# A limit of three scatters in flight, and VectorE's work of a second half placed between the rests of the parts

## The chip, the core and the metric

One core of a Trainium2 chip runs the whole program in one launch. The metric is the device time of that launch in microseconds (us), the median of several runs. The engines are TensorE (PE), VectorE (DVE), ScalarE (ACT), GpSimd (POOL) and SyncE (SP, which here issues most DMAs); each runs its own list of instructions in order, and they meet at semaphores.

## What is computed

A Macaron block on x of shape (2, 1024, 128), that is 2048 tokens of width 128: a mixture-of-experts FFN, attention, and the same FFN again.

```python
def _L0_attn_ref(x, W_qkv_v, W_qkv_u, W_o_v, W_o_u):
    qkv = x @ W_qkv_v.T @ W_qkv_u.T                       # rank 32; 16 heads of 8
    scores = jnp.einsum('bhtd,bhsd->bhts', q, k) * scale
    attn = jax.nn.softmax(scores.astype(jnp.float32), axis=-1)
    y = jnp.einsum('bhts,bhsd->bhtd', attn, v)
    return y @ W_o_v.T @ W_o_u.T

def _L0_ffn_ref(x, ...):                                  # H = 128, I = 256, E = 32
    shared_out = silu(x @ sg) * (x @ su) @ sd
    topk_ids = argmax(x @ gate_w); scores = sigmoid(max(x @ gate_w))
    sorted_x = (x * scores)[argsort(topk_ids)]
    routed = silu(ragged(sorted_x, rg)) * ragged(sorted_x, ru); routed = ragged(routed, rd)
    return shared_out + routed[inverse order]

x = x + 0.5 * _L0_ffn_ref(_layernorm(x), ...)
x = x + _L0_attn_ref(_layernorm(x), ...)
x = x + 0.5 * _L0_ffn_ref(_layernorm(x), ...)             # the same weights
```

## The kernel before

The 2048 tokens are 16 tiles of 128, in four quads of four tiles; a sequence is half of them, two quads. The residual `xres`, the normalized rows `xn` and their transpose `xnT` stay in SBUF.

**An FFN** (`ffn(n)`, n = 0 and 1) finds each token's expert and from it a slot in a list of 64-row pages kept in HBM (`rows_dram`, L166). GpSimd waits for `slots_ready` at every fourth tile and scatters the tile's 128 rows of 132 float32 (66 KB) with one indirect DMA (L535 to L542); the next one is issued as soon as the instruction before is through, and all of them count on one semaphore, `scattered`. SyncE waits at L400 until all 16 have landed and then loads two pages per turn into `xe` (L408). There are 32 turns: transpose, gate and up projection, SiLU, product, transpose, down projection, and a scatter of the results by token into `y_dram` (GpSimd, L549). A turn's first load must have landed before TensorE's first transpose (L1352). In the first FFN, 12 MB of experts' weights are being loaded by SyncE's queue while the scatters run (L391 to L396), and GpSimd clears the stacks behind its scatters (`clear_stacks`, L524); SyncE also blanks the second FFN's list in that FFN's turns (`clear`, L403). In the second FFN the slots of the first three quads are computed during attention's last unit, and their 12 scatters are issued then; the last four follow when the last quad's slots are there.

At the end of an FFN SyncE reads `y_dram` back in four loads, one per quad, into `y_back` (L423), and VectorE adds half of it to the residual (L857).

**The start of attention** is an order written out by hand on each engine. VectorE (L1091): `normalize(1, 0, 2)` for quads 0 and 1 (additions L857, statistics L825 and L828, the inverse deviation by twelve small dependent operations, rows L846), the last shared-expert addition (L891), then four rests (L1098 to L1102), then the copies of the values (L1108), then `normalize(1, 2, 4)` for quads 2 and 3. `after(ins)` makes VectorE wait for its own instruction. Each q or k projection of 512 columns (TensorE, L1434) is cut into three bf16 parts: ScalarE takes the first (L731), VectorE the rest (L1101, which also waits for `part2_sb` of two projections before), ScalarE the second (L738), GpSimd the third (L591). SyncE stores the parts (L432, L437), waits until the first four projections' parts have landed (L469), loads stacks 0 and 1 with twelve DMAs each (L450, L452), then stores the other four's parts. TensorE's list is: transposes and projections of the first sequence, values, transposes of the second sequence (they wait for `xn_ready` and `xn_act_ready`), its projections, then the scores for the row maxima (L1482), of which the first waits for stack 0 (L1480). VectorE's row maxima (L1118) read these; the units of attention come behind 24 of them.

Of the kernel before, what the change touches and what calls it, by code (L numbers as in the profile page):

```python
# [9 lines left out]
ALU = mybir.AluOpType  # L10
# [5 lines left out]
TILES = 16  # L16
# [10 lines left out]
BLANKS = 4  # L27
BATCH_TILES = TILES // 2
NOWHERE = 4 * TOKENS
EPS = 1e-5  # L30


# [115 lines left out]
def build(nc, x_in, w_qkv_v, w_qkv_ut, w_o_v, w_o_ut, gate_w, sh_gate, sh_up, sh_down, r_gate, r_up, r_down, out):  # L148
# [9 lines left out]
    with ExitStack() as ctx:  # L158
        def sb(name, shape, dt=F32):
            return ctx.enter_context(nc.sbuf_tensor(name, shape, dt))  # L160

        def sem(name):
            return ctx.enter_context(nc.semaphore(name))
# [22 lines left out]
        xres = sb("xres", [P, TILES, P])  # L186
        xn = sb("xn", [P, TILES, ROW])
# [68 lines left out]
        y_back = [y_part(3 * (g // 2))[:, g % 2 * BANK:(g % 2 + 1) * BANK].rearrange("p (t h) -> p t h", h=P) for g in range(QUADS)]  # L256
# [26 lines left out]
        out_ready = sem("out_ready")  # L283
# [10 lines left out]
        eid_row = sem("eid_row")  # L294
        woff_ready = sem("woff_ready")
        slots_ready = sem("slots_ready")
        scattered = sem("scattered")
        shg_ps = sem("shg_ps")
        shsilu_sb = sem("shsilu_sb")
        shh_sb = sem("shh_sb")  # L300
# [1 line left out]
        shy_added = sem("shy_added")  # L302
# [13 lines left out]
        y_loaded = [sem(f"y_loaded{g}") for g in range(QUADS)]  # L316
# [31 lines left out]
        quad = lambda g: slice(4 * g, 4 * g + 4)  # L348
# [28 lines left out]
        def _(sp):  # L377
# [19 lines left out]

            def ffn(n):

                sp.wait_ge(scattered, 16 * TILES * (n + 1))  # L400

                def clear(j):
                    sp.dma_start(rows_dram[1][bass.ds(j * P, P), :], empty_row[:, :]).then_inc(prefilled[1], 16)  # L403

                def load(j, r):
                    at_least(sp, xeT_ps, n * TURNS + j - 3)
                    at_least(sp, ids_done, n * TURNS + j - 3)
                    sp.dma_start(xe[r][:, :], rows_dram[n].rearrange("(s q) r -> s q r", s=2)[:, bass.ds(j * PAGE, PAGE), :]).then_inc(xe_loaded[r], 16)  # L408

                for r in range(4):  # L410
                    load(r, r)
                if n == 0:
                    for r in range(4):
                        clear(r)
                with sp.Fori(1, TURNS // 4) as k:
                    for r in range(4):
                        load(4 * k + r, r)
                        if n == 0:
                            clear(4 * k + r)
                for i in range(4):  # L420
                    sp.wait_ge(y_stored[i], ring_signals(n + 1, i, i))
                for g in range(QUADS):
                    sp.dma_start(y_back[g], quad_rows(y_dram[n], g)).then_inc(y_loaded[g], 16)  # L423
# [72 lines left out]
        def _(pool):  # L496
# [35 lines left out]
            def ffn(n):  # L532

                pool.wait_ge(prefilled[n], 16 * (1, TURNS)[n])
                for t in range(TILES):  # L535
                    if t % 4 == 0:
                        pool.wait_ge(slots_ready, n * QUADS + t // 4 + 1)
                        if n == 0:
                            pool.wait_ge(rows_weighed, t // 8 + 1)
                    nc.gpsimd.indirect_dma_start(  # L540
                        rows_dram[n], bass.IndirectOffsetOnAxis(slot_i[:, t:t + 1].bitcast(U32), 0),
                        xn[:, t, :], None).then_inc(scattered, 16)  # L542
                if n == 0:
                    clear_stacks()

                def store(j, r):
                    pool.wait_ge(y_done, n * TURNS + j + 1)
                    pool.sem_inc(stores_begun, 1)
                    nc.gpsimd.indirect_dma_start(  # L549
                        y_dram[n], bass.IndirectOffsetOnAxis(slot_token[:, r:r + 1].bitcast(U32), 0),  # L550
                        yb[r % 4][:, :], None, bounds_check=TOKENS - 1, oob_is_err=False).then_inc(y_stored[r % 4], 16)

                with pool.Fori(0, TURNS // 8) as k:
                    for r in range(8):
                        store(8 * k + r, r)
# [253 lines left out]
        def _(dve):  # L809
            own = Tally(dve_own)  # L810

            def after(ins):
                dve.wait_ge(dve_own, own.done(ins))
# [8 lines left out]
            def statistics(first, last):  # L822

                for t in range(4 * first, 4 * last):
                    ins = nc.vector.bn_stats(stats[:, t, :], xres[:, t, :])  # L825
                after(ins)
                for t in range(4 * first, 4 * last):
                    ins = nc.vector.bn_aggr(mv[:, t, :], stats[:, t, :])  # L828
                after(ins)
# [20 lines left out]
            def normalize(use, first=0, last=QUADS):  # L850

                if use:
                    for g in range(first, last):
                        x = xres[:, quad(g), :]
                        dve.wait_ge(y_loaded[g], 16 * ((use + 1) // 2))
                        dve.wait_ge(shy_added, 2 * (use - 1) + g + 1)
                        ins = nc.vector.scalar_tensor_tensor(out=x, in0=y_back[g], scalar=0.5, in1=x,  # L857
                                                             op0=ALU.mult, op1=ALU.add)
                        if use == 3:
                            ins.then_inc(out_ready, 1)  # L860
                    if use == 3:
                        return
                    after(ins)
                    statistics(first, last)
                else:
                    input_statistics(first, last)
                scaled_rows(first, last)

            def input_statistics(first, last):
                for g in range(first, last):  # L870
# [3 lines left out]
            def scaled_rows(first, last):  # L874
                inverse_std(first, last)

                tiles = slice(4 * first, 4 * last)
                nc.vector.scalar_tensor_tensor(out=shift[:, tiles], in0=mv[:, tiles, 0], scalar=-1.0, in1=rstd[:, tiles],
                                               op0=ALU.mult, op1=ALU.mult).then_inc(rstd_ready, 1)
                for g in range(first, last):  # L880
                    rows(g, 3)
# [209 lines left out]
            def attention():  # L1091
# [3 lines left out]
                for q in range(SH_AHEAD[0], QUADS):  # L1095
                    sh_add(0, q)

                for i in range(4):  # L1098
                    dve.wait_ge(part0_sb, i + 1)
                    at_least(dve, part2_sb, i - 1)  # L1100
                    nc.vector.tensor_tensor(rest_sb[i % 2], bank[4 + i % 4][:, :], part_sb[i % 4][:, 0, :],  # L1101
                                            ALU.subtract).then_inc(rest_ready, 1)  # L1102
                dve.wait_ge(stacks_cleared, 1)
                for i in range(2):
                    dve.wait_ge(v_ps, i + 1)
                    src = values_src(i)
                    for g in range(HEADS // GH):
                        ins = nc.vector.tensor_copy(values_dst(i, g), src[:, g])  # L1108
                    ins.then_inc(v_sb, 1)
                normalize(1, 2, 4)  # L1110

                def row_max(j):

# [496 lines left out]
```

## Time and profile before

| | us |
|---|---|
| median of 3 runs | 625.29 |
| lowest and highest run | 623.42, 626.84 |
| the profiled execution | 626.68 |
| its span in the trace | 624.9 |

| engine | busy, us | share of the span |
|---|---|---|
| TensorE matmul | 543.3 | 87% |
| VectorE | 463.6 | 74% |
| ScalarE | 386.5 | 62% |
| GpSimd | 148.3 | 24% |

The trace gives, for one execution, every instruction's start and duration, what ended the idle time before it, and for DMAs the time from issue to landing. "Landing" is counted from the start of the issuing instruction until the last increment of its semaphore. A row of a timeline is: start in us, duration in us (from the first start to the last end where it ends in x and a count), engine, line, operation, output and input tiles, and in brackets the engine's idle time before it and what ended that. A row of the chain is: start, us, and what carried the chain. A row of the windows is: the stretch, its length, the busy time of TensorE's matmuls, TensorE's weight loads, VectorE, ScalarE and GpSimd (instructions in brackets), then the granted clock, the mean busy share of the 16 DMA engines, and GB/s. Row labels such as L540 are lines of the kernel before. The granted clock is the share of TensorE's full 2.4 GHz: 1.00 is that, 0.50 is 1.2 GHz. The chain that ended last is followed back from the last instruction, step by step to what released it.

### The profile page before, as it was taken

What the parts mean: (1) busy time and instruction counts of PE and PEld (TensorE: products, weight loads), DVE (VectorE), ACT (ScalarE), POOL (GpSimd) and SP (SyncE); (2) the same over time, 40 slices, a digit from 0 to 9 for tenths busy, and PEclk for the clock granted to TensorE, in tenths of its full rate; (3) what the DMA queues carried; (4) which work ended last, traced back from release to release, by engine and by line L of the source; (5) the groups of instructions that cost most, each with busy time, mean ns of one, the idle gap of its engine ahead of it and who ended that gap; (6) DMA issues with size and microseconds to landing.
All of it is one profiled execution on the core that took longest, in us unless ns stands there. A gap on an engine that the chain in (4) does not pass through costs nothing.

```text
span 624.9 us, 13827 instructions
## 1 busy us (share of the span) xinstructions
PE 543.3 (87%) x4594; PEld 211.8 (34%) x4594; DVE 463.6 (74%) x869; ACT 386.5 (62%) x831; POOL 148.3 (24%) x238
## 2 busy tenths in 40 slices
PE   3884999944689999999999999999999988699991
PEld 3551444522231222222222222222224445434440
DVE  5861444456579899999999999999996778444442
ACT  2521344313513899999999999999997864134440
POOL 2275344524500000000000000000000015225452
PEclk9996999987755999999999999999999999999996
DMA  8995222122341000101001010000000001111114
GB/s 269 350 365 178 77 87 84 49 75 101 111 141 51 2 4 1 53 2 34 23 1 53 3 49 7 4 1 2 2 3 2 2 10 44 35 40 55 51 39 145
DMA packets 39280, 40.70 MB, mean 65 GB/s; under 512 B 5193, under 2 KB 33502, under 8 KB 39216
## 3 DMA queue, kind: packets, MB, share of 16 engines
q1 hardware_dynamic: 36144, 35.58, 18.1%
q0 software_dynamic: 3072, 4.28, 2.1%
q8 instruction: 38, 0.62, 0.4%
q14 instruction: 26, 0.21, 0.1%
HBM read 26.85 MB, written 14.88 MB: 67 GB/s over the span
## 4 chain that ended last, share of the span: by engine, by line
PE 71%; DVE 12%; DMA 7%; issue 4%; ACT 3%; POOL 2%; SPq 0%; POOLq 0%; ACTq 0%; DVEq 0%
PE bank L1505 22%; PE pair L1482 19%; PE pair L1366 8%; PE bank L1383 5%; DVE rowmax L1118 4%; DMA xe<-rows 3%; PE pair L1375 3%; PE pair L1202 2%; PE bank L1354 2%; POOL rows L540 1%; ACT oT L791 1%; PE bank L1274 1%; PE bank L1494 1%; PE bank L1515 1%; PE bank L1434 1%
## 5 line engine op out<-in xcount | busy, mean ns | idle before, releaser
L1118 DVE TENSOR_REDUCE rowmax<-pair 128x1 f32<-128x1024 f32 x256 | 294.6, 1216 | 15.6 <-PE pair L1482 15.5
L778 ACT ACTIVATE arena<-bank 128x512 f32<-128x512 f32 x500 | 271.1, 597 | 30.6 <-PE bank L1494 23.5
L1482 PE MATMUL pair<-k_stack,q_stack 48*128 48x512 bf16 x512 | 162.7, 403 | 11.0 <-DVE rowmax L1118 10.1
L1505 PE MATMUL bank<-arena 128*32 128x256 f32 x2048 | 161.3, 393 | 3.1 <-ACT oT L791 0.7
L1494 PE MATMUL bank<-q_stack,k_stack 51*128 51x512 bf16 x500 | 152.2, 386 | 0.4 <-ACT arena L778 0.4
L1064 DVE TENSOR_TENSOR arena<-pair,arena 128x256 f32<-128x256 f32 x64 | 39.6, 619 | 74.5 <-ACT arena L685 64.8
L549 POOL DMA_INDIRECT y<-yb,slot_token x64 | 62.9, 983 | 87.3 <-ACT yb L690 83.6
L1505 PEld LDWEIGHTS bank<-arena 128*32 128x32 f32 x2048 | 43.4, 108 | 98.5 <-issue 63.5
L1366 PE MATMUL pair<-w_exp,xeT 128*64 x128 | 69.0, 622 | 0.4 <-ACT xeT L680 0.4
L1368 PE MATMUL pair<-w_exp,xeT 128*64 128x512 f32 x128 | 69.1, 622 | 0.0
L1482 PEld LDWEIGHTS pair<-k_stack,q_stack 48*128 48x128 bf16 x512 | 28.4, 95 | 117.7 <-DVE rowmax L1118 83.7
L540 POOL DMA_INDIRECT rows<-xn,slot_i x32 | 31.0, 968 | 71.1 <-DVE slot_i L982 62.3
L690 ACT ACTIVATE yb<-bank 128x128 f32<-128x128 f32 x64 | 17.8, 278 | 48.5 <-PE bank L1385 48.5
L685 ACT ACTIVATE arena<-pair 128x256 f32<-128x256 f32 x64 | 24.6, 384 | 31.6 <-PE pair L1368 31.4
L1383 PE MATMUL bank<-w_exp,arena 128*64 x256 | 41.6, 285 | 0.3 <-DVE arena L1057 0.3
L1385 PE MATMUL bank<-w_exp,arena 128*64 128x128 f32 x256 | 41.7, 285 | 0.0
L567 POOL COPY arena<-v_all 128x288 f32<-128x288 f32 x16 | 8.1, 510 | 128.7 <-PE bank L1505 128.7
L576 POOL TENSOR_TENSOR mpart<-zeros,rowmax 128x16 bf16<-128x16 f32 x16 | 3.6, 223 | 146.0 <-DVE rowmax L1118 146.0
L1494 PEld LDWEIGHTS bank<-q_stack,k_stack 51*128 51x128 bf16 x500 | 30.1, 94 | 11.8 <-ACT arena L778 5.5
L1202 PE MATMUL pair<-identf,xn 128*128 128x128 f32 x48 | 10.3, 372 | 27.3 <-DVE xn L846 20.8
L680 ACT ACTIVATE xeT<-bank 128x128 f32<-128x128 f32 x64 | 17.3, 273 | 20.7 <-PE bank L1354 20.2
L1354 PE MATMUL bank<-identf,xe 128*128 128x128 f32 x64 | 19.5, 307 | 12.2 <-DMA xe<-rows 10.3
(197 smaller groups left out, 582.7 us busy)
## 6 DMA issues: line engine op xcount, KB each, us to landing
xe<-rows SPq DMA_DIRECT2D x64, 66.0 KB
w_exp<-in_r_gate SPq DMA_DIRECT2D x4, 1024.0 KB, 12.7
w_exp<-in_r_up SPq DMA_DIRECT2D x4, 1024.0 KB, 13.5
w_exp<-in_r_down SPq DMA_DIRECT2D x4, 1024.0 KB, 13.2
rows<-q_stack SPq DMA_DIRECT2D x1, 2112.0 KB, 8.6
rows<-empty_row SPq DMA_DIRECT2D x32, 66.0 KB
q_stack<-y SPq DMA_DIRECT2D x8, 256.0 KB, 3.6
q_parts<-arena SPq DMA_DIRECT2D x12, 128.0 KB, 2.1
```

The source lines that it names most:

```text
L540: nc.gpsimd.indirect_dma_start(rows_dram[n], bass.IndirectOffsetOnAxis(slot_i[:, t:t + 1].bitcast(U32), 0), xn[:, t, :], None).then_inc(sc ...
L549: nc.gpsimd.indirect_dma_start(y_dram[n], bass.IndirectOffsetOnAxis(slot_token[:, r:r + 1].bitcast(U32), 0), yb[r % 4][:, :], None, bounds ...
L778: nc.scalar.activation(prob[c % 2 * GH + head_of(u, c, k)], ring_bank("score", STEPS * u + i), ACT.Exp, scale=SCALE).then_inc(prob_ready, 1)
L1064: nc.vector.tensor_tensor(h_sb[r % 2].rearrange("p (c i) -> p i c", c=2), by_pair(bank[r % 2][:, INNER:2 * INNER]), by_pair(silu_sb[r % 2] ...
L1118: nc.vector.tensor_reduce(rowmax[u % 2][:, m:m + 1], pair[j % 2][:, :], AX_X, ALU.max).then_inc(smax_read, 1)
L1366: nc.tensor.matmul(bank[r % 2][0:PAGE, :], xeT[r % 2][:, 0:PAGE], w_exp[:, bass.ds(e, 2 * INNER)], start=True, stop=True)
L1368: nc.tensor.matmul(bank[r % 2][PAGE:P, :], xeT[r % 2][:, PAGE:P], w_exp[:, j * WROW:j * WROW + 2 * INNER], start=True, stop=True).then_inc ...
L1383: nc.tensor.matmul(bank[(4, 7)[r % 2]][0:PAGE, 0:P], hT_sb[r % 2][:, c * P:c * P + PAGE], w_exp[:, bass.ds(e + at, P)], start=(c == 0), st ...
L1385: ins = nc.tensor.matmul(bank[(4, 7)[r % 2]][PAGE:P, 0:P], hT_sb[r % 2][:, c * P + PAGE:(c + 1) * P], w_exp[:, j * WROW + at:j * WROW + at ...
L1482: ins = nc.tensor.matmul(pair[j % 2][:, part * BANK:(part + 1) * BANK], q_stack[r][rows, half, l, t * P:(t + 1) * P], k_stack[r][rows, l, ...
L1494: nc.tensor.matmul(ring_bank("score", i), k_stack[r][rows, l, c * P:(c + 1) * P], q_stack[r][rows, half, l, :], start=True, stop=True).the ...
L1505: ins = nc.tensor.matmul(bank[6][32 * h:32 * (h + 1), cols], v_grp[u % 2][:, c, h, :], prob[c % 2 * GH + h][:, cols], start=(c == 0 and w ...
```

## The change

The semaphore `scattered` becomes three, used in turn by the scatters of both FFNs. Ahead of scatter number m (counted over both FFNs, from 0) GpSimd waits, from the fourth on, until scatter m - 3 has landed. SyncE's wait for all scatters becomes three waits with the same meaning.

In attention, `normalize(1, 2, 4)` is taken apart. The addition and the statistics of quad 2 stand ahead of rest 0; the addition of quad 3 between rests 0 and 1; its statistics between rests 1 and 2; the inverse deviation and the rows of both quads behind rest 3; the copies of the values come after them. `add_back` is the loop of additions out of `normalize`, unchanged.

```diff
--- before.py
+++ after.py
@@ -27,6 +27,7 @@
 BLANKS = 4
 BATCH_TILES = TILES // 2
 NOWHERE = 4 * TOKENS
+IN_FLIGHT = 3
 EPS = 1e-5
 
 
@@ -294,7 +295,7 @@
         eid_row = sem("eid_row")
         woff_ready = sem("woff_ready")
         slots_ready = sem("slots_ready")
-        scattered = sem("scattered")
+        scattered = [sem(f"scattered{i}") for i in range(IN_FLIGHT)]
         shg_ps = sem("shg_ps")
         shsilu_sb = sem("shsilu_sb")
         shh_sb = sem("shh_sb")
@@ -397,7 +398,8 @@
 
             def ffn(n):
 
-                sp.wait_ge(scattered, 16 * TILES * (n + 1))
+                for i in range(IN_FLIGHT):
+                    sp.wait_ge(scattered[i], 16 * len(range(i, TILES * (n + 1), IN_FLIGHT)))
 
                 def clear(j):
                     sp.dma_start(rows_dram[1][bass.ds(j * P, P), :], empty_row[:, :]).then_inc(prefilled[1], 16)
@@ -537,9 +539,12 @@
                         pool.wait_ge(slots_ready, n * QUADS + t // 4 + 1)
                         if n == 0:
                             pool.wait_ge(rows_weighed, t // 8 + 1)
+                    use, ring = divmod(n * TILES + t, IN_FLIGHT)
+                    if use:
+                        pool.wait_ge(scattered[ring], 16 * use)
                     nc.gpsimd.indirect_dma_start(
                         rows_dram[n], bass.IndirectOffsetOnAxis(slot_i[:, t:t + 1].bitcast(U32), 0),
-                        xn[:, t, :], None).then_inc(scattered, 16)
+                        xn[:, t, :], None).then_inc(scattered[ring], 16)
                 if n == 0:
                     clear_stacks()
 
@@ -850,14 +855,7 @@
             def normalize(use, first=0, last=QUADS):
 
                 if use:
-                    for g in range(first, last):
-                        x = xres[:, quad(g), :]
-                        dve.wait_ge(y_loaded[g], 16 * ((use + 1) // 2))
-                        dve.wait_ge(shy_added, 2 * (use - 1) + g + 1)
-                        ins = nc.vector.scalar_tensor_tensor(out=x, in0=y_back[g], scalar=0.5, in1=x,
-                                                             op0=ALU.mult, op1=ALU.add)
-                        if use == 3:
-                            ins.then_inc(out_ready, 1)
+                    ins = add_back(use, first, last)
                     if use == 3:
                         return
                     after(ins)
@@ -865,6 +863,16 @@
                 else:
                     input_statistics(first, last)
                 scaled_rows(first, last)
+
+            def add_back(use, first, last):
+                for g in range(first, last):
+                    x = xres[:, quad(g), :]
+                    dve.wait_ge(y_loaded[g], 16 * ((use + 1) // 2))
+                    dve.wait_ge(shy_added, 2 * (use - 1) + g + 1)
+                    ins = nc.vector.scalar_tensor_tensor(out=x, in0=y_back[g], scalar=0.5, in1=x, op0=ALU.mult, op1=ALU.add)
+                    if use == 3:
+                        ins.then_inc(out_ready, 1)
+                return ins
 
             def input_statistics(first, last):
                 for g in range(first, last):
@@ -1095,11 +1103,21 @@
                 for q in range(SH_AHEAD[0], QUADS):
                     sh_add(0, q)
 
-                for i in range(4):
+                def part_rest(i):
                     dve.wait_ge(part0_sb, i + 1)
                     at_least(dve, part2_sb, i - 1)
                     nc.vector.tensor_tensor(rest_sb[i % 2], bank[4 + i % 4][:, :], part_sb[i % 4][:, 0, :],
                                             ALU.subtract).then_inc(rest_ready, 1)
+
+                after(add_back(1, 2, 3))
+                statistics(2, 3)
+                part_rest(0)
+                after(add_back(1, 3, 4))
+                part_rest(1)
+                statistics(3, 4)
+                part_rest(2)
+                part_rest(3)
+                scaled_rows(2, 4)
                 dve.wait_ge(stacks_cleared, 1)
                 for i in range(2):
                     dve.wait_ge(v_ps, i + 1)
@@ -1107,7 +1125,6 @@
                     for g in range(HEADS // GH):
                         ins = nc.vector.tensor_copy(values_dst(i, g), src[:, g])
                     ins.then_inc(v_sb, 1)
-                normalize(1, 2, 4)
 
                 def row_max(j):
```

## Rows read from the trace of the kernel before

**Rows 1.** The page's part 4: chain that ended last, shares by engine, whole span.

```profile
PE 71%; DVE 12%; DMA 7%; issue 4%; ACT 3%; POOL 2%; SPq 0%; POOLq 0%; ACTq 0%; DVEq 0%
```

**Rows 2.** Timeline of GpSimd (POOL), 20 to 70 us.

```profile
25.97 1.15 POOL L540 DMA_INDIRECT rows<-xn,slot_i  x1 [21.98 <-DVE slot_i L982]
...
45.12 0.96 POOL L540 DMA_INDIRECT rows<-xn,slot_i  x1 [0.30 <-issue]
...
48.18 7.96 POOL L528 MEMSET k_stack<- 32x1024 int32 x8
```

**Rows 3.** Instructions of L540, 20 to 50 us: landings of its DMAs.

```profile
DMA to landing us min/median/max: 5.5/6.0/6.6
```

**Rows 4.** Busy time by windows, 50 to 54 us.

```profile
50.00:52.00 2.00, 0.00 (x0) 0.00 (x0) 0.00 (x0) 0.00 (x0) 1.89 (x3) 0.89 1.09 355
52.00:54.00 2.00, 0.00 (x0) 0.00 (x0) 0.00 (x0) 0.00 (x0) 1.89 (x3) 0.50 0.40 118
```

**Rows 5.** The chain of work, 20 to 60 us.

```profile
45.12 5.54 DMA rows<-xn,slot_i
...
51.42 5.05 DMA xe<-rows
```

**Rows 6.** Busy time by windows, 62 to 124 us.

```profile
62.00:124.00 62.00, 60.69 (x460) 29.22 (x456) 28.79 (x93) 24.88 (x88) 28.27 (x29) 1.00 0.26 75
```

**Rows 7.** Timeline of VectorE (DVE), 124 to 168 us.

```profile
144.52 0.69 DVE L1101 TENSOR_TENSOR arena<-bank,arena 128x512 f32<-128x512 f32 x1 [3.56 <-ACT arena L731]
145.38 0.69 DVE L1101 TENSOR_TENSOR arena<-bank,arena 128x512 f32<-128x512 f32 x1 [0.17 <-ACT arena L731]
...
150.60 1.78 DVE L857 SCALAR_TENSOR_TENSOR xres<-q_stack,xres 128x512 f32<-128x512 f32 x2
152.41 1.65 DVE L825 BATCH_NORM_STATS2 stats<-xres 128x6 f32<-128x128 f32 x8
154.09 0.64 DVE L828 BATCH_NORM_AGGREGATE mv<-stats 128x2 f32<-128x6 f32 x8
...
157.27 1.62 DVE L846 TENSOR_SCALAR xn<-xres,mv,rstd 128x128 f32<-128x128 f32 x6
```

**Rows 8.** Timeline of TensorE (PE), 124 to 168 us.

```profile
158.22 1.94 PE L1202 MATMUL pair<-identf,xn 128*128 128x128 f32 x8 [10.01 <-DVE xn L846]
...
165.71 0.61 PE L1482 MATMUL pair<-k_stack,q_stack 48*128 48x512 bf16 x4
```

**Rows 9.** The chain, 124 to 204 us: the first row maxima.

```profile
166.36 8.09 DVE rowmax L1118 x7
```

**Rows 10.** Timeline of VectorE, 530 to 533 us.

```profile
531.55 0.16 DVE L982 TENSOR_TENSOR slot_i<-slot_f,first_slot 128x4 int32<-128x4 f32 x1
```

**Rows 11.** Timeline of GpSimd, 500 to 560 us.

```profile
531.99 0.96 POOL L540 DMA_INDIRECT rows<-xn,slot_i  x1 [4.57 <-DVE slot_i L982]
```

**Rows 12.** Instructions of L540, 25.9 to 27.4 us: first landing.

```profile
DMA to landing us min/median/max: 6.0/6.0/6.0
```

**Rows 13.** Instructions of L540, 500 to 531 us: landings, second FFN.

```profile
DMA to landing us min/median/max: 2.3/2.3/3.3
```

**Rows 14.** Timeline of TensorE, 540 to 556 us.

```profile
545.25 0.42 PE L1354 MATMUL bank<-identf,xe 128*128 128x128 f32 x2 [1.66 <-DVE xres L891]
```

**Rows 15.** Timeline of GpSimd, 124 to 168 us.

```profile
148.73 2.27 POOL L591 TENSOR_TENSOR arena<-arena 128x512 bf16<-128x512 f32 x2 [0.42 <-ACT arena L738]
```

**Rows 16.** Timeline of SyncE (SP, the DMA queue), 124 to 205 us.

```profile
151.10 1.18 SPq L432 DMA_DIRECT2D k_parts<-arena  x2
155.13 0.77 SPq L450 DMA_DIRECT2D q_stack<-q_parts  x1
...
162.25 0.29 SPq L452 DMA_DIRECT2D k_stack<-k_parts  x1
```

**Rows 17.** Instructions of L437 (q parts), 147 to 152 us: landings.

```profile
DMA to landing us min/median/max: 2.1/2.1/2.2
```

**Rows 18.** Instructions of L432 (k parts), 147 to 153 us: landings.

```profile
DMA to landing us min/median/max: 2.8/3.1/3.3
```

## The prediction

> **What bounds the kernel now.** I read the chain of work that ended last first, for the whole and then for the two places that the change touches, then the timelines of the engines in these places, then the landings. For the whole, TensorE carries 71% of the chain and DMA 7% [rows 1]: what counts is whether TensorE starts a stage later or sooner, not how busy another engine is. The reader is to see three stages.
>
> First FFN: GpSimd issues the 16 scatters of rows without a break, the first at 25.97 us, the last at 45.12 [rows 2], so (45.12 - 25.97) / 15 = 1.28 us apart. They land 5.5 to 6.6 us after their start, 6.0 at the median [rows 3], so that 6.0 / 1.28 = 4.7 are under way. In that time the DMA engines are full with the experts' weights: share 1.09 in 50 to 52 us, and 0.40 in the two us after it [rows 4]. The chain runs over the last scatter's landing (45.12 + 5.54 = 50.66) and the first loads of rows (to 56.47) [rows 5]. TensorE has nothing to do meanwhile; from 62 to 124 us it is busy 60.69 of 62.00 [rows 6]. So a delay of the last landing is a delay of all 32 turns and of what follows; no slack stands behind it.
>
> Start of attention: VectorE waits 3.56 us for the first part of q (to 144.52), then does the rests, the values and the second half's additions, statistics and rows up to 158.9 [rows 7]; TensorE stands for 10.01 us up to 158.22, works to 165.7 and then begins the row maxima at 165.71 without a wait [rows 8]. From there VectorE's row maxima are the chain [rows 9].
>
> Second FFN: its first 12 scatters have DVE's work and attention's last unit beside them, its last four start at 531.99.
>
> **Part 1, three under way, first FFN.** Scatter t now waits for the landing of t - 3. A wait that ends costs up to the next scatter's start about what it costs in the second FFN: the slots are written at 531.55 + 0.16 = 531.71 [rows 10] and the scatter starts at 531.99 [rows 11], 0.28 us. A round of three thus takes max(3 x 1.28, landing + 0.28). With 6.0 it is 6.28 instead of 3.84. Is 6.0 a matter of how many are under way? The very first scatter had none ahead of it and took 6.0 as well [rows 12]; so I take the landing as independent of the limit. Starts: t = 0, 3, 6, 9, 12 at 25.97, 32.25, 38.53, 44.81, 51.09. The other two chains run 1.28 and 2.56 us behind, so t = 13 starts near 52.4. By then the weights are through. Of 16 scatters four (0.27 MB, at 350 GB/s 0.8 us) have moved behind the full stretch [rows 4], so it ends near 51.2 instead of 52. After that a scatter lands as in the second FFN, 2.3 us, 3.3 at most [rows 13]. So t = 12 lands by 54, t = 14 starts at 53.7 and t = 15 at 55.0, held by the issue interval alone; it lands at 57.4, with 2.3 to 2.5 us. That is 57.4 - 50.7 = +6.7 us. Bounds: with landings of 5.5 (the lowest of rows 3) a round is 5.78, t = 12 starts at 49.1, t = 15 about 53.5 and lands near 56, +5.3; with 6.6 throughout (round 6.9), t = 12 starts at 53.5, t = 15 at 57.5, +9.2. Value 6.7, since the median of 16 is 6.0.
>
> What is queued behind the waits: on GpSimd the clearing of the stacks (memsets from 46.08, the last eight of 7.96 us to 56.1 [rows 2]) moves to about 56 to 66, 3 us into the turns. GpSimd's next work is the first page's store, in the fourth turn; 32 turns fill some 68 us, so that is 6 us or more into the turns: covered by 3 us, and without that cover it would cost what it overlaps. Who waits: SyncE for all 16 landings (three waits where one was, two more of some 0.03 us: 0.1 us), then TensorE and VectorE for the loaded rows. The loads themselves took 5.05 us [rows 5] and keep that: taking less is possible as the weights are out of their way (up to 1 us, the low side). TensorE now stands longer before the turns; it was granted 0.50 in 52 to 54 us already [rows 4] and 1.00 from 62 [rows 6], so the first turns run at half level before and after, and I move that stretch with them; an estimate of +-1 us stays for where it ends.
>
> The Trainium skill ("DMA: Bandwidth & Descriptors", section on the anatomy of one DMA) gives a DMA from GpSimd about 2.0 us plus bytes / 436 GB/s; for 66 KB this is an estimate of 2.15 us. By that figure alone three under way would never bind, and part 1 would be 0. The trace agrees with it in the quiet second FFN (2.3 us) and contradicts it beside the weights (6.0 us); the measurement decides.
>
> **Part 1, second FFN.** Landings of 2.3 to 3.3 us [rows 13] are below 3.84 - 0.28 = 3.56, so t - 3 has always landed when t is due. The extra waits cost GpSimd's queue some 0.03 us each; of the last four that is 0.1 us, and TensorE takes the first loaded rows at 545.25 after 1.66 us of waiting for a shared-expert addition of VectorE [rows 14], which covers it. The loads are issued from 538 us and take some 5: about 1.5 us of cover, without which it would cost the 0.1. Zero.
>
> **Part 2, additions and statistics between the rests.** Nothing is added but the order: two additions (1.78 for both [rows 7]), statistics (1.65 + 0.64), then twelve small operations (from 154.09 + 0.64 = 154.73 to 157.27) and the rows. Addition 2 and its statistics, 0.85 + 0.83 + 0.32 + two steps = 2.1 us, fit into the 3.56 us for which VectorE stood; q_stack's y rows were loaded long before. The first rest stays at 144.52. Addition 3 comes ahead of rest 1: 145.38 [rows 7] becomes about 145.97 (+0.6). Statistics 3 (1.2 us) come ahead of rest 2, which then starts near 147.9. Behind it are ScalarE's second part and GpSimd's third part of 1.14 us; GpSimd's last two ran from 148.73 to 151.00 [rows 15], now to 151.65. SyncE begins the k parts at 151.10, right behind the q parts, and the last of them at about 151.7 (151.10 + half of 1.18) [rows 16]: it is held by its own issues, so +0.05 us only. Then rests end at 149.3, the twelve small operations (2.5 us) end at 151.8, and TensorE can transpose from about 152.6, 5.6 us earlier. The values' copies (1.66 us) move behind, to 155.1, before TensorE needs their banks.
>
> Where the 5.6 us go: TensorE ends its projections near 160.2, but the first row maximum needs the first stack, and SyncE issues its twelve loads from 155.13 on; the twelfth is the one at 162.25 [rows 16]. The trace has no landing for them. Bounds from the nearest: q part stores land in 2.1 us [rows 17], k part stores in up to 3.3 [rows 18]: 164.35 to 165.55, against 165.71 now. Gain 0.2 to 1.4 us; middle 0.75. What is late next is the stack, not VectorE. TensorE will have stood for some 5 us before the first row maximum and may be at half level: two matmul pairs then cost about 0.3 us more, once, as the row maxima (8.09 us for seven, 1.16 each [rows 9]) hide the rest. Part 2: -0.5 us, from -1.4 to +0.7 (0.6 of late parts not covered by SyncE, and 0.3).
>
> **Sum.** +6.7 + 0.1 - 0.5 = +6.3 us. The profiled execution took 626.68 us (span 624.9, 1.8 around it): 633.0. The median of the runs is 625.29, 1.4 lower; I forecast against it: 631.5 us.
>
> **The rivals.**
> 1. The limit does not bind, because landings shorten when fewer are under way: with 3.5 us or less (the point from which it decides) a round stays 3.84. For it: 4.7 were under way, and a queue of scatters served one per 1.28 us would look like this. Against it: the first scatter, alone, took 6.0. Part 1 is then 0, the sum -0.5 to -1.4: 624.8 us, not slower. Chance 0.07. The fixed cost in "DMA: Bandwidth & Descriptors" of the Trainium skill leads to this same case.
> 2. They shorten in part, to 4.5 to 5 us: rounds of about 5, t = 12 at 46 to 47, t = 15 at 51, landing at 54 to 55: +3.5 to +4.5, with part 2 629 us. For and against as above, and that the first rows' loads may come quicker. Chance 0.13.
> 3. The stacks are no bound and attention begins the full 5.6 us earlier: 631.5 - 5.1 = 626.4. Against: the stack's twelve issues take 7.4 us of SyncE's time behind the stores. Chance 0.04.
> 4. Part 2 turns into a loss: the late rests reach SyncE's stores, and the stack lands 0.6 later at 3.3 us: +0.4, with half level +0.7; 632.7. Or the clock returns later in the first turns, +1. Chance 0.10.
> The forecast itself has 0.66.
>
> **How the numbers follow.** Forecast 631.5, the likeliest. Its own range, from part 1's 5.3 and the extremes of part 2, is 629.3 to 634. To 8 in 10: 628.2 to 634.0 takes in rival 2 and rival 4, and leaves out 1, 3 and the upper bound of 6.6 us per landing. Half a per cent, about what a measurement of this kernel can tell from no change, is 3.1 us: up to 628.4 is "same". Rivals 1 and 3 and the low end of 2 make 0.12 of same; faster needs both rival 1 and the full 5.6 us, 0.02; slower 0.86.
>
> **What would show each step.** In the profile after: GpSimd's scatters of the first FFN in threes with gaps (idle until a DMA lands) of about 2.4 us per round, the last one starting near 55, its landing near 57, the first gate matmul near 63 instead of 57; the second FFN's scatters still 1.27 apart. In attention (shifted by 6 to 7): VectorE idle of some 1.5 us ahead of the first rest, transposes about 5.6 us earlier in relation to the first rest, a new wait of the first row-max matmul for the stack's DMA of 4 to 5 us. It is wrong if the landings under the limit are below 5 us, or if the row maxima start over 2 us earlier or any later in relation to the first rest.

## The result, and the profile after

| | median, us | lowest to highest | runs |
|---|---|---|---|
| before | 625.43 | 622.84 to 626.84 | 10 |
| changed | 633.35 | 631.17 to 634.93 | 10 |

The ratio is 1.0128, with a 95% interval of 1.0106 to 1.0149: 7.9 us slower. The forecast was 631.5 us, in 628.2 to 634.0.

The profiled execution of the changed kernel took 631.50 us (span 629.8), 1.9 below its median; that of before took 626.68, 1.3 above its own. So the two traces are only 4.8 us apart. They are compared place by place below, and times are compared by the medians.

GpSimd's timeline in the first FFN, which answers to [rows 2] (columns as there):

```profile
25.89 1.15 POOL L545 DMA_INDIRECT rows<-xn,slot_i  x1 [21.90 <-DVE slot_i L990]
...
28.61 0.96 POOL L545 DMA_INDIRECT rows<-xn,slot_i  x1 [0.30 <-issue]
32.37 1.06 POOL L545 DMA_INDIRECT rows<-xn,slot_i  x1 [2.80 <-DMA rows<-xn,slot_i]
...
38.86 0.96 POOL L545 DMA_INDIRECT rows<-xn,slot_i  x1 [2.15 <-DMA rows<-xn,slot_i]
...
42.30 0.96 POOL L545 DMA_INDIRECT rows<-xn,slot_i  x1 [1.03 <-DMA rows<-xn,slot_i]
44.98 0.96 POOL L545 DMA_INDIRECT rows<-xn,slot_i  x1 [1.73 <-DMA rows<-xn,slot_i]
...
51.44 0.96 POOL L545 DMA_INDIRECT rows<-xn,slot_i  x1 [1.77 <-DMA rows<-xn,slot_i]
...
55.52 0.96 POOL L545 DMA_INDIRECT rows<-xn,slot_i  x1 [0.30 <-issue]
...
58.57 7.97 POOL L530 MEMSET k_stack<- 32x1024 int32 x8
73.64 1.00 POOL L554 DMA_INDIRECT y<-yb,slot_token  x1 [7.10 <-ACT yb L695]
```

The scatters come in threes, each round begins when a DMA has landed, and rounds start at 25.89, 32.37, 38.86, 44.98 and 51.44: 6.4 us a round at the mean. The threes are loose: inside a round GpSimd also waits for landings, as the 1.03 us ahead of 42.30 show. The last scatter starts at 55.52 instead of 45.12. Behind it the memsets end at 66.5, and the first store of results starts at 73.64 after 7.10 us of standing idle: that cover held. The chain of work in the same stretch, against [rows 5]:

```profile
28.61 6.83 DMA rows<-xn,slot_i
...
42.30 6.15 DMA rows<-xn,slot_i
...
48.71 5.28 DMA rows<-xn,slot_i
...
55.52 2.28 DMA rows<-xn,slot_i
...
58.56 5.05 DMA xe<-rows
```

Where the chain of before went through GpSimd's issues, it now goes through landings. The last ends at 55.52 + 2.28 = 57.80 (50.66 before), and the load behind it takes 5.05 us as before. The landings of the first twelve and of the last four, against [rows 3]:

```profile
DMA to landing us min/median/max: 5.3/6.0/6.8
DMA to landing us min/median/max: 2.3/2.3/2.8
```

Attention's start: VectorE's timeline against [rows 7], GpSimd's against [rows 15], TensorE's against [rows 8], SyncE's against [rows 16].

```profile
150.42 0.69 DVE L1109 TENSOR_TENSOR arena<-bank,arena 128x512 f32<-128x512 f32 x1 [1.44 <-ACT arena L736]
151.03 0.68 DVE L872 SCALAR_TENSOR_TENSOR xres<-q_stack,xres 128x512 f32<-128x512 f32 x1
151.74 0.69 DVE L1109 TENSOR_TENSOR arena<-bank,arena 128x512 f32<-128x512 f32 x1
...
155.24 1.03 DVE L841 TENSOR_SCALAR seed<-var 128x8 int32<-128x8 int32 x1
156.31 1.08 DVE L842 TENSOR_SCALAR rstd<-seed 128x8 int32<-128x8 int32 x1
```

```profile
155.09 2.26 POOL L596 TENSOR_TENSOR arena<-arena 128x512 bf16<-128x512 f32 x2 [0.76 <-ACT arena L743]
```

```profile
160.26 1.94 PE L1219 MATMUL pair<-identf,xn 128*128 128x128 f32 x8 [6.21 <-DVE xn L851]
...
170.66 0.61 PE L1499 MATMUL pair<-k_stack,q_stack 48*128 48x512 bf16 x4 [2.86 <-DMA k_stack<-k_parts]
```

```profile
157.00 1.17 SPq L434 DMA_DIRECT2D k_parts<-arena  x2
161.02 0.77 SPq L452 DMA_DIRECT2D q_stack<-q_parts  x1
...
168.15 0.29 SPq L454 DMA_DIRECT2D k_stack<-k_parts  x1
```

TensorE's transposes start 160.26 - 150.42 = 9.84 us after the first rest, 13.70 before. But its first row-max matmul has a wait that was not there before: 2.86 us for the stack's DMA. It starts 20.24 us after the first rest, 21.19 before: of 3.9 us only 0.95 arrive. Two of VectorE's small operations (L841, L842) took 1.03 and 1.08 us, where their like took 0.17 before. GpSimd's last two subtractions ran beside them, from 155.09 to 157.35 us.

Read from these timelines, with one more place each from the same views, in us:

| | before | changed |
|---|---|---|
| last scatter starts | 45.12 | 55.52 |
| first gate matmul | 56.92 | 64.05 |
| first rest | 144.52 | 150.42 |
| first row-max matmul | 165.71 | 170.66 |
| span | 624.9 | 629.8 |

### The profile page after: what moved, and what is told of

Read it like the earlier page. It is cut to its first block, busy times and chain, and to the rows that moved or that the text cites. A ratio compares the mean times of both kernels' runs of the same rounds, so it can differ in the third digit from the quotient of the medians.

```text
span 629.8 us, 13834 instructions
## 1 busy us (share of the span) xinstructions
PE 542.8 (86%) x4594; PEld 211.2 (34%) x4594; DVE 464.8 (74%) x869; ACT 386.5 (61%) x831; POOL 147.6 (23%) x238
## 4 chain that ended last, share of the span: by engine, by line
PE 65%; DVE 12%; DMA 11%; issue 5%; ACT 3%; SPq 2%; POOL 1%; POOLq 0%; ACTq 0%; DVEq 0%
PE bank L1522 22%; PE pair L1499 18%; PE pair L1383 7%; PE bank L1400 5%; DMA xe<-rows 4%; DMA rows<-xn,slot_i 4%; DVE rowmax L1135 4%; PE pair L1392 2%; ACT oT L796 1%; PE bank L1371 1%; PE bank L1511 1%; PE bank L1532 1%; DMA q_stack<-y 1%; PE pair L1227 1%; PE pair L1219 1%
## 5 line engine op out<-in xcount | busy, mean ns | idle before, releaser
L1383 PE MATMUL pair<-w_exp,xeT 128*64 x128 | 68.3, 615 | 0.4 <-ACT xeT L685 0.4
L1385 PE MATMUL pair<-w_exp,xeT 128*64 128x512 f32 x128 | 68.3, 616 | 0.0
```

What stands on the lines that cost most here:

```text
L1383: nc.tensor.matmul(bank[r % 2][0:PAGE, :], xeT[r % 2][:, 0:PAGE], w_exp[:, bass.ds(e, 2 * INNER)], start=True, stop=True)
L1385: nc.tensor.matmul(bank[r % 2][PAGE:P, :], xeT[r % 2][:, PAGE:P], w_exp[:, j * WROW:j * WROW + 2 * INNER], start=True, stop=True).then_inc ...
```

## The experiments

All are timed against the kernel before on the same chip, whose medians there were 625.79 (first four kernels), 626.11 (the next four) and 626.77 (the last).

**The limit alone.** The kernel before with the three semaphores and the waits, attention as it was:

```diff
+                    use, ring = divmod(n * TILES + t, IN_FLIGHT)
+                    if use:
+                        pool.wait_ge(scattered[ring], 16 * use)
```

> Part 1 alone. Theory (a scatter takes about 6.0 us to land beside the weights, whatever is under way; the delay of the last landing is passed on whole): last landing of the first FFN near 57.8 us as in the changed kernel, time +7 us over the kernel before, 6 to 8.5, all of it in front of the first turn. Rival (the medians' +7.9 us contains a loss from the new order in attention): part 1 alone gives +5 to +6 and the rest is lost in attention.

Measured: 633.84 us against 625.79, ratio 1.0130 (1.0111 to 1.0149), +8.05 us. In its trace the last scatter starts at 55.52 and the first gate matmul at 64.01, as with the whole change, and the first row-max matmul at 172.37, 6.66 us later than before. So the limit alone accounts for the whole loss.

**The new order alone.** The changed kernel with the one semaphore and no waits among the scatters:

```diff
-                    use, ring = divmod(n * TILES + t, IN_FLIGHT)
-                    if use:
-                        pool.wait_ge(scattered[ring], 16 * use)
```

> Part 2 alone. Theory (what is late next is the first stack, at the end of SyncE's twelve loads): the second half's transposes start 4 to 5 us earlier than before, the first row maximum waits for the stack and starts 0.7 to 1.3 us earlier than 165.71 us; time -0.5 to -1.3 us. Rival (the early transposes are what the end needs): -4 us. Rival (late rests and a lower clock at the row maxima): 0 to +1 us.

Measured: 626.11 us against 625.79, ratio 1.0007 (0.9995 to 1.0018), +0.3 us, from -0.3 to +1.1: no difference, at the edge between the theory and its second rival. Its timelines of TensorE and SyncE:

```profile
142.35 5.29 PE L1446 MATMUL bank<-xnT,w_qkv 128*128 128x512 f32 x8
...
155.38 1.94 PE L1214 MATMUL pair<-identf,xn 128*128 128x128 f32 x8 [5.96 <-DVE xn L846]
...
166.32 1.04 PE L1494 MATMUL pair<-k_stack,q_stack 48*128 48x512 bf16 x4 [4.37 <-DMA k_stack<-k_parts]
```

```profile
148.42 3.83 SPq L437 DMA_DIRECT2D q_parts<-arena  x6
...
163.45 0.29 SPq L452 DMA_DIRECT2D k_stack<-k_parts  x1
```

The wait for the stack is there (4.37 us), as the theory has it, and all of the gain goes into it: the transposes start 155.38 - 145.00 = 10.38 us after the first rest (13.70 before), but the row-max matmul starts 166.32 - 145.00 = 21.32 us after it, 0.1 us later than before. The stores of the parts began 148.42 - 145.00 = 3.42 us after the first rest here, 2.70 in the changed kernel's trace (SyncE's first q part at 153.12). TensorE's eight passes of the first projections took 5.29 us here, 4.10 there. The granted clock was 0.75 from 144.0 to 147.5 us here and 1.00 from 149.7 to 152.0 there, so a larger part of them ran at half level. ScalarE's work on the first projection's second part then stands behind a wait for the second projection, 1.07 us here and 0.26 there. The forecast gain of 0.2 to 1.4 us at the stack is thus small enough to be lost to the level of TensorE's clock.

**Four under way.**

```diff
-IN_FLIGHT = 3
+IN_FLIGHT = 4
```

> The changed kernel with four under way instead of three. Theory of a fixed landing: a round of four takes max(4 x 1.27, 6.0 + 0.3) = 6.3 us, one scatter per 1.57 us, t = 12 starts at 25.9 + 3 x 6.3 = 44.8, t = 15 at 48.7 and lands near 54: +3.4 us for part 1 and with part 2 +2.5 us, 1.5 to 3.5. Rival (landings get shorter the fewer are under way, so that three cost what they cost for another reason): no difference to the kernel before, or the same +7 as with three.

Measured: 631.40 us, ratio 1.0088 (1.0069 to 1.0108), +5.6 us. The direction is the theory's, the size was 3 us too small. The chain shows only 0.5 us of that:

```profile
25.89 6.30 DMA rows<-xn,slot_i
32.18 0.02 issue
...
32.98 5.87 DMA rows<-xn,slot_i
...
50.51 4.01 DMA rows<-xn,slot_i
...
55.34 4.99 DMA xe<-rows
```

The landing is 6.30 us, as expected, but from the landing to the next start pass 32.98 - 32.18 = 0.80 us, not 0.28. That is so in each of the rounds of four, whose first scatter also stands behind the wait for its slots (every fourth scatter does). In the changed kernel's chain the same scatter, t = 8, takes from 41.50 to 42.30, the others 0.27; there it falls into one start of four, here into every round. A round is thus 6.95 us (25.89, 32.98, 39.64, 46.73), and the last scatter starts at 50.51 instead of the 48.7 that I had. It lands at 54.52, near the 54 of the forecast, since a landing that late takes 4.01 us only, and the first gate matmul is at 60.78: +3.9 where I had +3.4. The other 2.5 us are not explained by the starts of the scatters. In the trace the turns end 4.8 us later than before (130.05 against 125.27), the first row-max matmul starts 3.7 us later (169.39) and the second FFN's first gate matmul 6.0 us later (552.03 against 546.05), with a half-level stretch in the head of the second FFN between them (below). That this level is what the medians contain is not shown.

**Five under way.**

```diff
-IN_FLIGHT = 3
+IN_FLIGHT = 5
```

> The changed kernel with five under way. Theory: five issues take 5 x 1.27 = 6.35 us, as much as landing + wait (6.3), so the limit hardly binds: last landing within 0.8 us of the kernel before's 50.67, and the time is that of part 2 alone, -1.3 to +0.3 us. Rival (the waits or the three semaphores cost by themselves, in both FFNs): +1 us or more.

Measured: 627.35 us, ratio 1.0031 (1.0016 to 1.0046), +1.6 us. That is outside the theory's range and inside the rival's, but not for the rival's reason. Five issues take 6.35 us, and single landings are longer than the median. The landings, GpSimd's timeline and the chain:

```profile
DMA to landing us min/median/max: 5.6/6.0/7.8
```

```profile
36.64 0.96 POOL L545 DMA_INDIRECT rows<-xn,slot_i  x1 [2.00 <-DMA rows<-xn,slot_i]
```

```profile
47.03 5.57 DMA rows<-xn,slot_i
```

The landing of 7.8 us is that of the third scatter, which starts at 28.61 and lands near 36.4. The eighth (t = 7) waits for it and starts at 36.64, 1.7 us later than an unheld one would. At t = 12 the restart behind two waits (0.8 us, as above) costs 0.3 more. So the last scatter starts at 47.03, 1.9 us late, and the first gate matmul at 58.99, 2.1 us late. A limit costs by the longest landings, not by the median, and the same waits cost nothing measurable where they do not bind (the limit in the second FFN only, below). Limits of 3, 4, 5 and none start the last scatter at 55.52, 50.51, 47.03 and 45.12 and cost 8.0, 5.6, 1.6 and 0 us; those of 4 and 5 were timed with the new order, which by itself measured +0.3 us (-0.3 to +1.1).

**A quiet stretch.** The limit alone, and the last three quarters of the experts' weights are issued when all scatters have landed:

```diff
             for e in range(0, EXPERTS, step):
+                if e == step:
+                    for i in range(IN_FLIGHT):
+                        sp.wait_ge(scattered[i], 16 * len(range(i, TILES, IN_FLIGHT)))
```

> Part 1 alone, with three quarters of the experts' weights issued only when all scatters of the first FFN have landed. Theory (6 us of landing are the weights' doing): once the first quarter is through, scatters land in 2.3 to 2.5 us and start 1.27 us apart although three may be under way; the whole is about 25 to 30 us slower as the weights come late. Rival (the first FFN's scatters are slow for another reason, or the waits cost by themselves): landings stay near 6 us and the starts come in threes.

Measured: 647.78 us in one run, 22 us slower, as the weights come late. The landings and GpSimd's timeline:

```profile
DMA to landing us min/median/max: 2.3/2.3/3.6
```

```profile
29.88 0.96 POOL L548 DMA_INDIRECT rows<-xn,slot_i  x1 [0.30 <-DMA rows<-xn,slot_i]
...
45.17 0.96 POOL L548 DMA_INDIRECT rows<-xn,slot_i  x1 [0.30 <-issue]
```

With the same limit of three, scatters start 1.27 us apart and the last at 45.17, and they land in 2.3 us, 3.6 at most. The mean busy share of the DMA engines is 0.16 from 26 to 46 us, where it was 1.09 from 26 to 50 us in the kernel before. So it is the weights beside them that make a landing 6.0 us and the limit a loss.

**The limit in the second FFN only.**

```diff
-                    if use:
+                    if use and n == 1:
                         pool.wait_ge(scattered[ring], 16 * use)
```

> The limit of three in the second FFN only, attention's order as before. Theory (landings of 2.3 to 3.3 us are there before the next scatter is due, and the first turn waits for VectorE): the second FFN's scatters start 1.27 us apart as before, no change of the time, -0.4 to +0.4 us. Rival (13 to 16 waits of GpSimd and SyncE's three instead of one cost by themselves and stand in the end's way): +0.5 us or more.

Measured: 625.87 us against 626.77, ratio 0.9992 (0.9977 to 1.0007): no difference. The scatters start as before, the last of the twelve at 526.31 (526.46 before), and where a DMA's landing ends a wait, that wait is as long as a usual issue:

```profile
516.20 0.96 POOL L545 DMA_INDIRECT rows<-xn,slot_i  x1 [0.30 <-DMA rows<-xn,slot_i]
```

**Earlier loads of the first stack.** The new order alone, and SyncE no longer waits for the k parts before it loads the q rows of stack 0:

```diff
-                for i in range(4):
-                    sp.wait_ge(parts_stored[i], 16 * part_stores(i))
-                load_stacks(0)
+                for i in range(2):
+                    sp.wait_ge(parts_stored[i], 16 * part_stores(i))
+                load_stacks(0, "q")
+                for i in range(2, 4):
+                    sp.wait_ge(parts_stored[i], 16 * part_stores(i))
+                load_stacks(0, "k")
                 load_stacks(1)
```

> Part 2 alone, and SyncE waits for the two q projections' parts only before it issues the six q loads of the first stack, and for the k parts' before the six k loads. Theory (the stack's twelve issues behind the k parts' landing are what part 2's earlier transposes ran into): the q loads are issued during the k parts' landing, the twelfth load about 2.5 us earlier in relation to the first rest, the first row maximum 3 to 4 us earlier than in the kernel before; time -3 to -4 us against the kernel before. Rival (part 2 gains nothing since VectorE's or ScalarE's work is what is late): 0 to -1 us.

Measured: 623.86 us against 626.11, ratio 0.9964 (0.9946 to 0.9981), -2.3 us (the interval goes from -3.4 to -1.2). SyncE's and TensorE's timelines:

```profile
150.12 1.17 SPq L432 DMA_DIRECT2D k_parts<-arena  x2
151.73 3.97 SPq L451 DMA_DIRECT2D q_stack<-q_parts  x6
155.81 3.76 SPq L454 DMA_DIRECT2D k_stack<-k_parts  x6
```

```profile
153.38 1.94 PE L1219 MATMUL pair<-identf,xn 128*128 128x128 f32 x8 [6.16 <-DVE xn L851]
...
161.76 0.61 PE L1499 MATMUL pair<-k_stack,q_stack 48*128 48x512 bf16 x4 [2.29 <-DMA k_stack<-k_parts]
```

The q loads fill the time in which the k parts land, the row-max matmul starts 161.76 - 143.54 = 18.22 us after the first rest instead of 21.19, 3.0 us earlier, and it still waits 2.29 us for the stack. The stack was what part 2 had run into. The forecast of -3 to -4 was too high: the twelfth load is issued by 159.57, 16.0 us after the first rest, which is 2.0 us earlier than before (162.54 - 144.52 = 18.0) and not 2.5, and the stack, not TensorE, is still what is late.

**The same loads without the new order.** The diff on SyncE's side is the same.

> The kernel before with the same earlier q loads and nothing else. Theory (there the projections on TensorE end last, at 165.7 us, and the stack is there before them): no change, -0.3 to +0.3 us. Rival (the stack was the bound before as well): -1 us or more.

Measured: 626.04 us against 626.11, ratio 1.0004 (0.9991 to 1.0017): no difference. The row-max matmul starts at 165.60 (165.71). Neither of the two changes alone gains anything that the runs can tell, together they gain 2.3 us: first TensorE's projections and then the stack stand at that place, about 1 us apart (the 0.95 us that arrived in the changed kernel).

**The small operations.** The new order with the earlier loads, as two experiments above, and the first three operations of the inverse deviation are put ahead of the last rest:

```diff
                 part_rest(2)
+                first_guess(2, 4)
                 part_rest(3)
-                scaled_rows(2, 4)
+                scaled_rows(2, 4, True)
```

> As q_first_order, and the three first operations of the inverse deviation stand ahead of the last rest, where GpSimd is idle. In the changed kernel two of them took 1.03 and 1.08 us instead of 0.17 beside GpSimd's subtractions. Theory (GpSimd's work holds these VectorE operations back): all three take 0.17 us, the second half's rows come 1 to 1.5 us earlier; the time is then q_first_order's, to 0.5 us less, as the stack is late next. Rival (they are slow for another reason, such as their operands): they are as slow in the new place, no change of the rows' time.

Measured: 622.36 us against 626.11, ratio 0.9944 (0.9922 to 0.9966), -3.8 us by the medians: the fastest kernel of the study. VectorE's and GpSimd's timelines:

```profile
147.82 0.17 DVE L840 TENSOR_SCALAR seed<-var 128x8 int32<-128x8 int32 x1
...
148.84 0.78 DVE L850 SCALAR_TENSOR_TENSOR newton<-rstd 128x8 f32<-128x8 f32 x1
...
149.86 1.01 DVE L852 SCALAR_TENSOR_TENSOR rstd<-newton,rstd 128x8 f32<-128x8 f32 x1
```

```profile
148.44 2.39 POOL L596 TENSOR_TENSOR arena<-arena 128x512 bf16<-128x512 f32 x2 [0.76 <-ACT arena L743]
```

In their new place, ahead of GpSimd's subtraction, the three take 0.16 to 0.17 us; so it isn't their operands. Two others, now beside the subtraction (148.44 to 150.83), take 0.78 and 1.01 in turn, and the last of these ends about when GpSimd's second one does. The Trainium skill ("SBUF — State Buffer", section "SBUF: two separate sides") describes a port pair that VectorE and GpSimd share as an exclusive lock, taken by VectorE operations in a 2-port performance mode, and contended for by those with two SBUF inputs when GpSimd reads SBUF. The trace agrees as far as it goes: operations of two SBUF inputs took 0.78 and 1.01 us, tensor_scalar in the changed kernel 1.03 and 1.08, and each of the held ones ends about when one of GpSimd's subtractions does. In which mode the tensor_scalar ran, no trace shows. The rows gain less than forecast: TensorE's transposes start 153.14 - 143.77 = 9.37 us after the first rest instead of 9.84, 0.5 us earlier and not 1 to 1.5, as the hold passed to later operations. The row-max matmul still starts at 161.75, after 2.41 us of waiting for the stack (161.76 without this edit). What this edit adds to the one above is therefore not shown to be a gain: the intervals of 0.9964 and 0.9944 overlap, and the traces start their row maxima at the same time.

## Why the prediction held, point by point

**The limit binds beside the weights, and a landing does not depend on it: right.** I took 6.0 us from the first scatter, which was alone. The first twelve landed in 5.3 to 6.8 us, 6.0 at the median, with three under way; with four and five the median was 5.9 and 6.0, the longest 7.1 and 7.8. The quiet stretch gave 2.3. Rivals 1 and 2 (shorter landings with fewer under way) are refuted.

**The starts: right, a little early.** Rounds of 6.28 were 6.4, t = 12 at 51.44 (51.09 forecast), t = 15 at 55.52 (55.0), its landing at 57.80 (57.4). The step of three independent chains passed over that a slower landing holds its own chain and that at every fourth scatter the restart takes 0.8 us instead of 0.28.

**No slack behind it: right.** 57.80 - 50.66 = 7.1, first gate matmul 64.05 - 56.92 = 7.1. The first loads did not get quicker (5.05 us in both). The +-1 us for the clock was used: the turns, from the first gate matmul to the first one of attention, took 67.6 us in the changed kernel's trace (to 131.63) and 68.3 before (to 125.27). The half-level stretch reached about 5 us into them before and about 3 in the changed kernel, an estimate from the granted clock of these windows, the first of before and the second of the changed kernel:

```profile
60.00:62.00 2.00, 2.00 (x7) 0.48 (x5) 0.32 (x1) 0.66 (x2) 0.00 (x0) 0.55 0.25 71
```

```profile
66.00:68.00 2.00, 2.00 (x8) 0.58 (x6) 0.61 (x2) 0.75 (x3) 0.54 (x1) 0.69 0.26 66
```

**The second FFN at zero: right**, by its timeline and by the experiment.

**Part 2: the stack is late next, as forecast; the gain of 0.5 us did not come.** The term was -0.5 us; alone it measured +0.3 (-0.3 to +1.1), which meets the -1.4 to +0.7 that I gave it but shows no gain. I had named row maxima that start any later against the first rest as a sign of being wrong: in the changed kernel they start 0.95 us earlier, with the new order alone 0.1 us later. Two steps failed. The transposes were to come 5.6 us earlier and came 3.9: I had costed the twelve small operations at the 0.2 us that they took when GpSimd was idle, and two of them took 1.8 us more beside its subtractions. For this reason, too, the new wait for the stack was 2.86 us and not the 4 to 5 that I had named. The late transposes cost nothing here, since the stack stands behind them. And I had held SyncE's stores for fixed against the first rest; they start 2.7 us after it before and in the changed kernel, and 3.4 with the new order alone, where more of the projections ran at half level.

**The sum: 1.9 us too low.** I had +6.3 us, the medians give +7.9. The limit costs 8.0 us by its own medians, where my two terms gave 6.8, and the new order alone measured +0.3 where I had -0.5. Of the limit's 1.2 us, 0.4 is the late last landing. The rest is not in the geometry of the trace: there the limit alone is 632.2 - 624.9 = 7.3 us longer. The execution that I summed against was a long one of its kernel (626.68, where the medians were 625.43 and 625.79), which would make up for it; in which stretch the difference lies, no trace shows. That the changed kernel's profiled execution took just the 631.50 us of the forecast is luck: it was among the shortest of its runs. The top of my range, 634, does not follow from my terms either: part 1's +9.2 and part 2's +0.7 would make 635.

## What to carry to other kernels

In these runs a limit on DMAs under way cost by its longest landings: it should cost nothing as long as it is larger than the longest landing divided by the time between two issues, and that landing has to be read in the stretch where the limit will act. By this working the 7.8 us seen with five would ask for seven (7.8 / 1.27 = 6.1); no run had six or seven. The same scatter took 2.3 us in a quiet stretch and 6.0 us beside a bulk load. Before work is moved forward into an engine's idle time, look at what else must be there when its user starts, with the issue time of that other chain; here both had to be moved for either to pay. Filling idle time of VectorE beside GpSimd's work can make small operations longer, here two of them six times as long.

## What the runs showed that I had not expected

The spread of the changed kernel's runs goes with TensorE's clock. In its runs the mean granted clock was 0.935 or 0.936 in those of 631.2 to 631.5 us, 0.932 or 0.933 at 632.8, and 0.930 in those of 633.9 to 634.9. It is no rule for all kernels: of the limit alone the shortest run (633.17 us) had the lowest clock, 0.927. In three kernels' traces (the new order alone, and limits of four and five) a half-level stretch lay in the head of the second FFN, at the same place of the program where the kernel before had full level:

```profile
535.00:538.00 3.00, 3.00 (x14) 3.00 (x15) 1.22 (x3) 0.00 (x0) 2.39 (x3) 0.50 0.22 70
```

```profile
535.00:538.00 3.00, 3.00 (x12) 1.57 (x11) 0.83 (x2) 0.60 (x1) 1.42 (x2) 1.00 0.14 45
```

From the first product with the values in attention to the second FFN's first gate matmul it was 549.17 - 202.66 = 346.5 us in the first of these and 546.05 - 201.46 = 344.6 before, 1.9 us, without any difference in the instructions between the two. Of this, 1.6 us lie in the head itself, from its first counting matmul (528.53 and 526.98). What TensorE had done before it fell, beyond the waits that the head of an FFN always has, I did not find out.

The second surprise is VectorE's operations held by GpSimd, 0.17 us alone and up to 1.08 beside a subtraction. In the kernel before the twelve operations lay where GpSimd stood, but its trace had a sign of it that I passed over: the first of the two additions behind the rests took 0.94 us while a subtraction of GpSimd ended beside it (149.84 to 150.99), and each of them took 0.68 in the changed kernel, where no subtraction ran.

```profile
150.60 0.94 DVE L857 SCALAR_TENSOR_TENSOR xres<-q_stack,xres 128x512 f32<-128x512 f32 x1
```
